# Splitting the second attention's weights and projecting its first row inside the experts' stage

**Trace summary.** One profiled execution on the slowest core, in us unless ns is written; L12 is line 12 of the kernel. 1 busy time (PEld: TensorE's weight loads), 2 busy tenths in 40 slices (PEclk: granted clock), 3 DMA queues, 4 the chain that ended last, 5 costly groups with the idle time before them and its releaser, 6 DMA issues. The chain is left out here.

```text
span 2058.9 us, 33528 instructions
## 1 busy us (share of the span) xinstructions
PE 1896.0 (92%) x12080; PEld 1468.2 (71%) x12080; DVE 1444.2 (70%) x2916; ACT 1283.8 (62%) x3061; POOL 649.4 (32%) x1021
## 2 busy tenths in 40 slices
PE   1999999999999999999999699975999999999997
PEld 1888878778878788888888588863656655655653
DVE  5786885977858858868678554425777777777773
ACT  3665674665756746657567564532677777777784
POOL 0353453543534535535435232222001011111112
PEclk9999999999999999999999899996999999999999
DMA  6110211111112111111111474302001011011001
GB/s 226 42 42 22 52 42 32 42 32 44 40 32 50 43 33 42 32 42 42 28 35 42 132 273 151 113 26 93 21 1 52 1 52 52 1 52 52 1 32 42
DMA packets 75748, 112.34 MB, mean 55 GB/s; under 512 B 8256, under 2 KB 49600, under 8 KB 75072
## 3 DMA queue, kind: packets, MB, share of 16 engines
q1 hardware_dynamic: 75040, 109.14, 18.1%
q10 hardware_dynamic: 544, 1.05, 0.2%
HBM read 55.64 MB, written 20.97 MB: 37 GB/s over the span
## 5 line engine op out<-in xcount | busy, mean ns | idle before, releaser
L1519 DVE TENSOR_REDUCE nm<-ps 128x1 f32<-128x512 f32 x512 | 336.8, 687 | 117.4 <-PE ps L1382 112.7
L1626 ACT ACTIVATE pt<-pst 128x512 f32<-128x512 f32 x512 | 296.9, 602 | 143.2 <-PE pst L1390 141.7
L804 POOL TENSOR_SCALAR pr<-pr,rinv 128x128 f32<-128x128 f32 (+3 forms) x512 | 264.1, 537 | 374.3 <-DVE rinv L692 374.3
L572 ACT ACTIVATE pr<-sc,nmax 128x128 f32<-128x128 f32 (+3 forms) x512 | 268.5, 527 | 143.4 <-DVE nmax L681 141.9
L681 DVE TENSOR_REDUCE nmax<-sc 128x1 f32<-128x128 f32 (+3 forms) x512 | 222.9, 483 | 76.7 <-PE sc L408 76.7
L1382 PE MATMUL ps<-kb,qb 96*128 96x512 f32 x512 | 238.9, 468 | 13.5 <-DVE nm L1519 11.1
L810 POOL TENSOR_TENSOR qk<-ra,rb 128x256 f32<-128x256 f32 x256 | 183.5, 739 | 206.6 <-DVE rb L703 170.8
L1390 PE MATMUL pst<-qb,kb 128*128 128x512 f32 x512 | 208.1, 408 | 6.7 <-ACT pt L1626 3.6
L1382 PEld LDWEIGHTS ps<-kb,qb 96*128 96x128 f32 x512 | 97.9, 192 | 145.4 <-issue 83.8
L420 PE MATMUL w<-ident,pr 128*128 128x128 f32 x1280 | 171.3, 281 | 25.7 <-DVE rb L703 19.8
L382 PE MATMUL w<-wq_hi,xt_hi 128*128 128x384 f32 x512 | 183.0, 358 | 2.4 <-DVE xt_lo L675 1.5
(11 more groups left out here) (205 smaller groups left out, 4558.5 us busy)
## 6 DMA issues: line engine op xcount, KB each, us to landing
k<-k SPq DMA_DIRECT2D x256, 128.0 KB, 2.2
raw<-in_w SPq DMA_DIRECT2D x16, 640.0 KB, 5.7
raw<-in_w SPq DMA_DIRECT2D x8, 704.0 KB, 4.2
xa<-in_x SPq DMA_DIRECT2D x2, 2048.0 KB, 13.8
x<-in_x SPq DMA_DIRECT2D x8, 512.0 KB, 3.9
x_scratch<-x SPq DMA_DIRECT2D x8, 512.0 KB, 2.9
xt_hi_scratch<-xt_hi SPq DMA_DIRECT2D x1, 4096.0 KB, 14.0
xt_lo_scratch<-xt_lo SPq DMA_DIRECT2D x1, 4096.0 KB, 22.9
```

The lines of the kernel that those rows point to most:

```text
L572: act.activation(pr[:, h, SOFF[i]:SOFF[i] + (i + 1) * P], sc[:, bank, at:at + (i + 1) * P], ACT.Exp, bias=nmax[:, h, i:i + 1], accum_out=r ...
L804: pool.tensor_scalar(p, p, rinv[:, h, i:i + 1], 1.0, ALU.mult, ALU.mult).then_inc(scaled, 1)
L1519: dve.tensor_reduce(nm[:, g % 2, i, h:h + 1], ps[:, i % 2, :], AXX, ALU.max, negate=True).then_inc(max_done, 1)
L1626: act.activation(pt[:, g % 2, h, i, :], pst[:, i % 2, :], ACT.Exp).then_inc(exp_done, 1)
```

**Timings so far.**

| | value |
|---|---|
| median of 3 runs | 2060.38 us (2059.51 to 2063.23) |
| profiled execution, its own time | 2060.63 us |
| its span in the profile | 2058.9 us |
| mean granted TensorE clock | 0.977 |
| TensorE busy | 1896.0 us, 92% |
| DVE busy | 1444.2 us, 70% |
| ScalarE busy | 1283.8 us, 62% |
| GpSimd busy | 649.4 us, 32% |

**Task.**

```python
# experts: token t of a row goes to expert t // 64
x = inputs.reshape(B, E, C, D)              # E = 8 experts, C = 64 tokens each
gate = jnp.einsum('becd,edf->becf', x, w1)  # f = 704
up = jnp.einsum('becd,edf->becf', x, w3)
out = jnp.einsum('becf,efd->becd', jax.nn.silu(gate) * up, w2)

# attention: 16 heads of 16, not causal
q = input_tensor @ wq.T + bq                # k and v alike
scores = jnp.einsum('bhsd,bhtd->bhst', q, k) / jnp.sqrt(jnp.float32(D))
out = jnp.einsum('bhst,bhtd->bhsd', jax.nn.softmax(scores, axis=-1), v)
return out @ wo.T + bo

x = x + s * g                               # s attention, g silu(experts)
```

**Modification.** The experts' block now also loads the attention's weights and biases, builds `sel` and `own`, splits the attention's weights in the slots of the last expert, and projects row 0 straight from `xt1_hi` and `xt1_lo` after the last down projection, in four PSUM banks. The split weights, `qn` and the biases get buffers that outlive the block (the half of the double buffer that expert 6 used becomes the attention's weights). The wait for the gate stores moves from the end of the block to just ahead of the load of row 0's gate. The block `attention1` loses its weight loads, splits and row 0's projection.

```diff
@@ experts
-        w1h, w1l = (t.sb(n, [P, 2, NC, FP1], F32R) for n in ("w1h", "w1l"))
+        w1h, w1l = ((first, t.sb(n, [P, NC, FP1], F32R)) for first, n in ((c.w1h0, "w1h1"), (c.w1l0, "w1l1")))
-        xn = t.sb("xn1", [P, 2, NT, C])
+        xn = c.qn[:].rearrange("p t n -> p (t n)")[:, 0:2 * NT * C].rearrange("p (r t n) -> p r t n", r=2, t=NT)
@@ sync
                 load(1)
+                sp.dma_start(c.bqkv1[:], io.bqkv1.partition_broadcast(P)).then_inc(a_bias_in, 16)
+                sp.dma_start(c.bo1[:], io.bo1.partition_broadcast(P)).then_inc(a_bias_in, 16)
...
+                sp.wait_ge(hi13, 2 * E1)
+                sp.wait_ge(lo13, 2 * E1)
+                sp.dma_start(r1[:], io.wqkv1.rearrange("(c p) n -> p c n", p=P)).then_inc(a_w_in, 16)
+                sp.wait_ge(hi2, E1)
+                sp.wait_ge(lo2, E1)
+                sp.dma_start(r2[:, 0:NC, :], io.wo1.rearrange("(c p) n -> p c n", p=P)).then_inc(a_w_in, 16)
                 store(E1 - 2)
                 store(E1 - 1)
-                sp.wait_ge(g_stored, 16 * NT * E1)
                 sp.wait_ge(xt_stored, 32)
@@ gpsimd: sel and own are built here, ahead of the experts
@@ scalar
+                def split_attention(part):
+                    if part == 0:
+                        act.wait_ge(down_done, NT * (E1 - 1))
+                        act.wait_ge(a_w_in, 32)
+                        act.mul(c.w1h0[:, :, 0:C], r1[:, :, 0:C], 0.25).then_inc(a_hi_done, 1)
+                    elif part == 1:
+                        act.copy(c.w1h0[:, :, C:], r1[:, :, C:]).then_inc(a_hi_done, 1)
+                    else:
+                        act.copy(c.w2h0[:, 0:NC, :], r2[:, 0:NC, :]).then_inc(a_hi_done, 1)
-                        if f in (1, 3, 5) and not last:
-                            split(e + 1, 1 - u, f // 2)
+                        if f in (1, 3, 5):
+                            if last:
+                                split_attention(f // 2)
+                            else:
+                                split(e + 1, 1 - u, f // 2)
@@ vector: the remainders in the same manner, the bias times 0.25, and behind the last expert
+                dve.wait_ge(a_bias_done, 1)
+                for i in range(NT):
+                    for j, (at, width) in enumerate(((0, 2 * C), (2 * C, C))):
+                        dve.wait_ge(a_proj_done, 2 * i + j + 1)
+                        dve.tensor_tensor(c.qn[:, i, at:at + width], w[:, (2 * i + j) % 4, 0:width], c.bqkv1[:, at:at + width],
+                                          ALU.add).then_inc(a_qn_done, 1)
@@ tensor
+                def project0(i):
+                    for j, (at, width) in enumerate(((0, 2 * C), (2 * C, C))):
+                        if i > 1:
+                            pe.wait_ge(a_qn_done, 2 * i + j - 3)
+                        out = w[:, (2 * i + j) % 4, 0:width]
+                        for k in range(NC):
+                            xh, xl = (a[:, k, i * P:(i + 1) * P] for a in (c.xt1_hi, c.xt1_lo))
...
                 for e in range(E1):
                     ffn(e, e % 2)
+                pe.wait_ge(a_hi_done, 2)
+                pe.wait_ge(a_lo_done, 2)
+                for i in range(NT):
+                    project0(i)
@@ attention1, sync
-                load_xs(0)
-                sp.dma_start(bqkv[:], io.bqkv1.partition_broadcast(P)).then_inc(bias_in, 16)
-                sp.dma_start(bo[:], io.bo1.partition_broadcast(P)).then_inc(bias_in, 16)
+                load_xs(1)
+                sp.wait_ge(c.g_stored, 16 * NT * E1)
                 load_xg(0)
-                sp.wait_ge(proj_done, 2 * NT)
-                load_xs(1)
@@ attention1: removed are the building of sel and own, the weight loads and splits, and
-                for i in range(NT):
-                    project(0, i)
```

More of the change, by code:

```diff
@@ L44 @@
 FM1 = (NF1 - 1) * P
+S3 = 3 * D1
 CE = T // E1
@@ L863, in experts @@
         r2 = t.sb("raw2", [P, NF1, C])
-        w1h, w1l = (t.sb(n, [P, 2, NC, FP1], F32R) for n in ("w1h", "w1l"))
-        w3h, w3l = (t.sb(n, [P, 2, NC, FM1], F32R) for n in ("w3h", "w3l"))
-        w2h, w2l = (t.sb(n, [P, 2, NF1, C], F32R) for n in ("w2h", "w2l"))
+        w1h, w1l = ((first, t.sb(n, [P, NC, FP1], F32R)) for first, n in ((c.w1h0, "w1h1"), (c.w1l0, "w1l1")))
+        w3h, w3l = (tuple(t.sb(f"{n}{u}", [P, NC, FM1], F32R) for u in range(2)) for n in ("w3h", "w3l"))
+        w2h, w2l = ((first, t.sb(n, [P, NF1, C], F32R)) for first, n in ((c.w2h0, "w2h1"), (c.w2l0, "w2l1")))
         hh, hl = (t.sb(n, [P, NF1, T], F32R) for n in ("hh", "hl"))
@@ L909, in experts @@
         g_done = t.sem("g_done1")
-        g_stored = t.sem("g_stored")
+        g_stored = c.g_stored
+        a_w_in = t.sem("a_w_in")
+        a_bias_in = t.sem("a_bias_in")
+        a_bias_done = t.sem("a_bias_done")
+        a_hi_done = t.sem("a_hi_done")
+        a_lo_done = t.sem("a_lo_done")
+        a_proj_done = t.sem("a0_proj_done")
+        a_qn_done = t.sem("a0_qn_done")
+        own_set = t.sem("own_set")
+        sel_set = t.sem("sel_set")
         GU1 = 2 * NF1 - 1
@@ L973, in _ @@
             def _(pool):
+                pool.memset(c.sel[2 * S3:P], 0.0).then_inc(sel_set, 1)
+                pool.wait_ge(sel_set, 1)
+                for row in (0, 2):
+                    for e in range(2):
+                        pool.affine_select(out=c.sel[2 * S3:P, e, :], in_=c.sel[2 * S3:P, e, :], compare_op=ALU.not_equal, fill=1.0,
+                                           base=-(row + e), pattern=[[0, T]], channel_multiplier=1).then_inc(sel_set, 1)
+                    pool.wait_ge(sel_set, 3 + row)
+                pool.memset(c.own[:], 1.0).then_inc(own_set, 1)
+                pool.wait_ge(own_set, 1)
+                for e, (base, sign) in enumerate(((S3 - 1, -1), (-S3, 1))):
+                    pool.affine_select(out=c.own[:, e:e + 1], in_=c.own[:, e:e + 1], compare_op=ALU.is_ge, fill=0.0,
+                                       base=base, pattern=[[0, 1]], channel_multiplier=sign).then_inc(own_set, 1)
+                pool.wait_ge(own_set, 3)
                 for e in range(E1):
@@ L987, in split @@
                         act.wait_ge(w13_in, 48 * e + 48)
-                        act.copy((w1h, w3h)[part][:, u], (r1, r3)[part][:]).then_inc(hi13, 1)
+                        act.copy((w1h, w3h)[part][u][:], (r1, r3)[part][:]).then_inc(hi13, 1)
                     else:
                         act.wait_ge(w2_in, 48 * e + 48)
-                        act.copy(w2h[:, u], r2[:]).then_inc(hi2, 1)
+                        act.copy(w2h[u][:], r2[:]).then_inc(hi2, 1)
+                def split_attention(part):
[7 more added lines that the diff above has]
+                        act.copy(c.w2h0[:, 0:NC, :], r2[:, 0:NC, :]).then_inc(a_hi_done, 1)
                 def ffn(e, u, last=False):
@@ L1034, in _ @@
                         act.wait_ge(w13_in, 48)
-                        act.copy(w1h[:, 0], r1[:]).then_inc(hi13, 1)
-                        act.copy(w3h[:, 0], r3[:]).then_inc(hi13, 1)
+                        act.copy(w1h[0][:], r1[:]).then_inc(hi13, 1)
+                        act.copy(w3h[0][:], r3[:]).then_inc(hi13, 1)
                 turned_hi(B - 1)
                 act.wait_ge(w2_in, 48)
-                act.copy(w2h[:, 0], r2[:]).then_inc(hi2, 1)
+                act.copy(w2h[0][:], r2[:]).then_inc(hi2, 1)
                 for e in range(E1):
@@ L1049, in split, with split_attention @@
                         hi, lo, raw = ((w1h, w1l, r1), (w3h, w3l, r3))[part]
-                        dve.tensor_tensor(lo[:, u], raw[:], hi[:, u].bitcast(F32), ALU.subtract).then_inc(lo13, 1)
+                        dve.tensor_tensor(lo[u][:], raw[:], hi[u][:].bitcast(F32), ALU.subtract).then_inc(lo13, 1)
                     else:
                         dve.wait_ge(hi2, e + 1)
-                        dve.tensor_tensor(w2l[:, u], r2[:], w2h[:, u].bitcast(F32), ALU.subtract).then_inc(lo2, 1)
+                        dve.tensor_tensor(w2l[u][:], r2[:], w2h[u][:].bitcast(F32), ALU.subtract).then_inc(lo2, 1)
+                def split_attention(part):
+                    dve.wait_ge(a_hi_done, part + 1)
+                    if part == 0:
+                        dve.scalar_tensor_tensor(out=c.w1l0[:, :, 0:C], in0=r1[:, :, 0:C], scalar=0.25,
+                                                 in1=c.w1h0[:, :, 0:C].bitcast(F32), op0=ALU.mult, op1=ALU.subtract).then_inc(a_lo_done, 1)
+                        dve.wait_ge(a_bias_in, 32)
+                        dve.tensor_scalar(c.bqkv1[:, 0:C], c.bqkv1[:, 0:C], 0.25, None, ALU.mult).then_inc(a_bias_done, 1)
+                    elif part == 1:
+                        dve.tensor_tensor(c.w1l0[:, :, C:], r1[:, :, C:], c.w1h0[:, :, C:].bitcast(F32), ALU.subtract).then_inc(a_lo_done, 1)
+                    else:
+                        dve.tensor_tensor(c.w2l0[:, 0:NC, :], r2[:, 0:NC, :], c.w2h0[:, 0:NC, :].bitcast(F32), ALU.subtract).then_inc(a_lo_done, 1)
```

(70 more changed lines are left out.)

**After the run.** The edit saved 1.0% of the run time.

The changed kernel took 2040.6 us, median of four runs (2038.85 to 2041.9), the kernel before 2061.59 us beside it (2059.51 to 2063.23). The ratio is 0.9898, with a 95% interval of 0.9881 to 0.9915: 21.0 us less, between 17.5 and 24.5.

What follows compares the result with a forecast made beforehand. Where the change acts, the prediction took a serial hand-over, not an engine at work, as the bound: ScalarE's first split 24.0 us earlier, less 0.7 for a cold TensorE, gives 23.3 us less, 2037.1 us; range 2033 to 2041.

Steps and rivals of the forecast that it cites:

- the first split: Start of attention, ScalarE's first split of q: begins near 1392.7, 24.0 us earlier, behind GpSimd's fills and the short copy.
- Ends of the moved projection: After the last down projection: four full-clock tiles of an estimated 2.1 us end near 1386.8, the last add near 1387.5.
- The opening: Start of attention: without the wait for the stores, 1.2 us for the hand-over, it opens near 1388.7.
- GpSimd's fills: Attention's start, ahead of ScalarE's first split: filling sn and vs takes 3.5 us, as in the old trace.
- The cold TensorE: Attention's transposes: after about 6 us idle, TensorE loses perhaps 1 us at a low clock; 0.7 is subtracted.
- The way it could have ended slower: All 512 score tiles: TensorE and DVE out of step, 0.06 us more each, 31 us, about 2068 us; slower 0.02.

**Why the prediction was right.**

The forecast was 23.3 us less, 2037.1 us, from this chain: TensorE goes on warm into the projection; the attention opens without waiting for the last stores; only GpSimd's 3.5 us of fills remain ahead of the first split of q; and 0.7 us are lost to a cold TensorE. Measured: 21.0 us less, 2040.6 us. The mechanism was right, and two terms were mis-sized.

**The main cause of the measured gain** is that work which stood in series between the last down projection and ScalarE's first split of q now runs under the last expert or without a gap behind it. From the first SiLU on the last expert's down projection to that split took 38.98 us before and 14.83 after, 24.15 us less. Experiments cut it in three: with the wait for the gate stores moved alone it was 3.80 us less (kernel 2055.6 us), with the weights' preparation moved too another 6.73 (2050.4 us), and the projection's move brought the other 13.62 (2040.6 us). The projection is the largest part because it no longer waits for row 0's tiles from DRAM and because TensorE reaches it at full clock.

Point by point:

- **Ends of the moved projection.** TensorE was said to end near 1386.8 at full clock, with the last add near 1387.5. Its last matmul started at 1386.39 and the add ended at 1387.13. The clock was 1.00 throughout; before, the same projection ran half at half clock (11.7 us on TensorE, now 8.6). No wait arose in the last expert: the attention's weights were split in the same slots as the others, and TensorE had no gap there.
- **The opening**, said 1388.7, was 1387.4. The hand-over took 0.3 us from the last add, not 1.2.
- **GpSimd's fills**, said 3.5 us as in the old trace, took 4.6 (1387.64 to 1392.23). This term was mis-sized: the long fill of vs took 1.80 us in the old trace and 2.89 now. DVE's four copies into kb are the cause, but not merely by running beside it. They ran beside it in the old trace too, where one of the copies was held up (3.4 us instead of 1.2) and the 3.5 us already held about 1 us of waiting. What the traces show to differ is which engine was at work first. In the changed kernel it was DVE, by 0.06 us. In the kernel with the projection put back it was GpSimd, by 0.10 us, and the long fill took 1.81 us; in the old trace GpSimd was still building own when the held-up copy began. That this order decides is likely but not shown, since no run changed it alone. The early opening (1.3 us) and the longer fills (1.1 us) nearly cancelled, and the first split came at 1392.36 where 1392.7 was said. That it was so close is luck. The same copies stretched GpSimd's second subtraction from 0.73 to 1.70 us. With the copies taken out of its way the three fills took 2.5 us, that subtraction 0.72, TensorE's first transpose came 2.1 us sooner behind the opening, and the kernel took 2037.4 us.
- **The cold TensorE**, said 0.7 us for a low clock after "an idle stretch of about 6 us". The idle stretch was 9.0 us, and the prediction's own times gave more than 6: from 1386.8 to the split at 1392.7, and 2.3 us more to the transposes, as in the old trace. The low clock didn't end with the transposes. TensorE was granted 0.50 in four stretches up to 1439.8, with 1.00 between them, about 30 us at half clock behind the first split; the kernel before had about 20. The give-back of 4.2 us (165.1 us from the first split to row 0's output store, where the old kernel took 160.9) has three parts. 1.0 is the stretched subtraction. 1.2 is from the first transpose to the first exponential, 25.02 us instead of 23.80, and 25.04 in the kernel with the late bias loads, whose attention is the same: this is the term said 0.7. The third part, 2.05 from there to the store, belongs to this execution and isn't shown to be the change's: the kernel with the late bias loads took 133.95 us there, less than the 134.77 of the kernel before. With useless matmuls in TensorE's idle time the clock stayed at 1.00 up to 1432, the first transpose to the first exponential took 22.13 us, and the kernel 2035.75 us, 4.9 less than the changed kernel. That is more than the change had lost to the clock, because the old kernel's own loss there (23.80 against 22.13) is won as well. Two changes recover the 2.2 us up to the first exponential, the copies out of the way and the fillers; how they would add up was not tried.
- **Not seen at all:** the experts got slower. From their first gate matmul to the last SiLU they took 1.85 us more. About 1.0 of it is in the first two experts, where the loads of the biases were put ahead of 8 MB of stores and the weights that are split next; with those loads issued late the two experts took 46.05 us instead of 47.05. About 0.23 in each of experts 0, 2, 4 and 6 comes with the buffers that outlive the block: steps of 23.36 us in 2, 4 and 6 and 23.13 in experts 3, 5 and 7, where the kernel before has 23.14 in all six. Why these buffers are slower was not tried and stays open.
- **The way it could have ended slower**, the score tiles getting out of step, didn't happen: from row 0's store to the end took 481.3 us before and 481.0 after.

In these two executions luck helped the end result: the slower experts (1.85) were in no term and the losses behind the split were put at 0.7, but an earlier start of the experts, 1.57 us of its 2.03 from untouched code, made up for a part. The sum for the two profiled executions: 24.15 at the first split, less 4.24 to row 0's store, plus 0.31 behind it, less 1.85 in the experts, plus 2.03 at their first gate matmul, of which 1.57 had already come about in untouched code: 20.4 us.

**What to carry to other kernels.**

At a hand-over between stages, count what stands in series behind the last matmul, and price every item again for its new neighbours: look in the old trace at what ran beside an operation, because two engines that hold each other up can divide the wait anew when their starts shift, and loads that begin while slow stores drain can arrive late. A stretch taken away from a TensorE-bound kernel is worth less than its length when TensorE comes out of it idle; look at the granted clock over the next tens of microseconds, not only at the first instructions. When a part is moved to where an engine has room, look also at what the moved loads are now ahead of in their queue.

**What the runs showed of the hardware.**

- **The clock after an idle stretch.** The windows view of the changed kernel shows 0.61 in 1386.7 to 1395 and 0.52 in 1395 to 1399, behind an idle stretch of 9.0 us; eight transposes of 128x128 took 1.91 us there, where they took 1.05 at full clock. The clock did not rise once for all. Read in narrower windows it was one of two levels, and changed between them while TensorE was partly busy:

  | window, us | TensorE busy | granted clock |
  |---|---|---|
  | 1388.5 to 1398.5 | 2.85 of 10.0 us | 0.50 |
  | 1398.8 to 1402.0 | 1.08 of 3.2 | 1.00 |
  | 1402.2 to 1408.8 | 5.71 of 6.6 | 0.50 |
  | 1409.0 to 1412.2 | 2.45 of 3.2 | 0.99 |
  | 1412.4 to 1425.9 | 11.84 of 13.5 | 0.50 |
  | 1426.1 to 1436.0 | 8.06 of 9.9 | 1.00 |
  | 1436.3 to 1439.5 | 3.20 of 3.2 | 0.51 |
  | 1439.8 to 1465.0 | 24.49 of 25.2 | 1.00 |

  The means of 0.68, 0.84 and 0.94 in the wider windows are mixtures of the two. With fillers the clock was 1.00 from 1378 to 1425. The lower level is half of the upper one: the 128x512 matmuls of the projection start 0.43 us apart at 0.50 and 0.23 apart at 1.00. The Trainium skill, "TensorE: Matmul & The Clock Gate", section "What's actually happening", states these two levels, 1.2 GHz after idling and 2.4 GHz when busy; the traces agree on two levels a factor of two apart.
- **DVE and GpSimd.** DVE's 32x2048 copies and GpSimd's work hold each other up, and the wait falls on one or the other. Where DVE started 0.06 us ahead, GpSimd's long fill took 2.89 us; where GpSimd started 0.10 us ahead (the kernel with the projection put back) it took 1.81, and DVE's first copy 3.25. No run changed that order alone. GpSimd's subtraction beside a copy took 1.70 us instead of 0.73. Four copies took 7.38 us in the changed kernel, where alone they take 1.2 each; ScalarE's copies beside the same long fill left it at 1.80. The Trainium skill, "SBUF — State Buffer", section "Who interferes with whom", says that DVE copies and casts in a two-port mode contend with GpSimd for a shared pair of ports and that ScalarE never does. The runs agree that the two engines delay each other and that ScalarE's copies did not delay GpSimd; the ports themselves show in no trace.
- **Loads behind slow stores.** The four gate stores of 128 KB moved at 48 GB/s. With the wait moved alone, SyncE's next load issue, 0.7 us behind the last store's issue, took 3.31 us instead of 0.59, and the weights' load, issued by ScalarE, took 7.1 us instead of 4.8. Draining stores alone don't explain the slow issue: in the changed kernel the same load was issued 4.4 us behind the last store's, while the stores still moved at 48 GB/s, and took 0.58 us. Why is open.
- **A slower pace with the new buffers.** In the experts with the new buffers a step takes 0.23 us more, at a granted clock of 1.00 in both kernels. The gate and up matmuls of 128x512 start 0.233 us apart, where the kernel before has 0.227. The cause is open.
